# Causal mask of the row-maximum scores moved from TensorE products into a VectorE add-and-minimum, loop bodies written out

## What was changed

The mask product is left out, and the score product closes the bank by itself. The mask tile grows from 128 to 512 columns, zeros ahead of the triangle. On DVE `tensor_reduce` (maximum, negated) becomes `tensor_tensor_reduce`: it adds a slice of the mask, multiplies by -1, writes the result over the scores in PSUM, and takes the minimum into `nmax`. The loop over pairs 1 to 5 becomes written-out bodies for all pairs, on every engine.

```diff
@@ bodies @@
-    with eng.Fori(1, PAIRS - 2) as i:
+    for i in range(1, PAIRS):
         emit(i, range(ITEMS))
-    emit(PAIRS - 2, range(ITEMS))
-    emit(PAIRS - 1, range(ITEMS))
     emit(PAIRS, range(4))
@@ tiles @@
-        causal = sb("causal", [P, P], BF16)
+        causal = sb("causal", [P, S], BF16)
@@ scores_max, PE @@
-                        pe.matmul(dst[:, c0:c0 + w], QA[e][0:QK_ROWS, h % UNIT, qt * P:(qt + 1) * P],
-                                  KA[e][0:QK_ROWS, h % UNIT, 0:w], start=True, stop=False)
-                        last = pe.matmul(dst[:, c0 + w - P:c0 + w], identb[:, :], causal[:, :],
-                                         start=False, stop=True)
+                        last = pe.matmul(dst[:, c0:c0 + w], QA[e][0:QK_ROWS, h % UNIT, qt * P:(qt + 1) * P],
+                                         KA[e][0:QK_ROWS, h % UNIT, 0:w], start=True, stop=True)
@@ row_maxima, DVE @@
-                        ins = v.tensor_reduce(nmax[:, NT - 1 - r, h % H1:h % H1 + 1], for_max(i, x)[:, c0:c0 + w],
-                                              AX.X, ALU.max, negate=True)
+                        ins = v.tensor_tensor_reduce(for_max(i, x)[:, c0:c0 + w], for_max(i, x)[:, c0:c0 + w],
+                                                     causal[:, S - w:S], -1.0, -NEG, ALU.add, ALU.min,
+                                                     nmax[:, NT - 1 - r, h % H1:h % H1 + 1])
@@ constants @@
-        "causal": np.where(k > q, f(NEG), f(0)).astype(bf), ...
+        "causal": np.concatenate([np.zeros((P, S - P)), np.where(k > q, f(NEG), f(0))], 1).astype(bf), ...
```

More of the change, by code:

```diff
@@ L1458, in constants @@
         "ident": np.eye(P, dtype=f), "identb": np.eye(P, dtype=bf),
-        "causal": np.where(k > q, f(NEG), f(0)).astype(bf), "causal_t": np.where(q > k, f(NEG), f(0)).astype(bf),
+        "causal": np.concatenate([np.zeros((P, S - P)), np.where(k > q, f(NEG), f(0))], 1).astype(bf), "causal_t": np.where(q > k, f(NEG), f(0)).astype(bf),
         "band": np.where(np.stack(rows, 1), f(0), f(NEG)).astype(bf),
```

## The computation

```python
x = x + _L0_attn_ref(_layernorm(x), wq, wk, wv, wo)
x = x + _L0_ffn_ref(_layernorm(x), ...)     # two layers: local attention, 8 heads of 64, window 64, and a gated MLP

# in _L0_attn_ref, after the rotary embedding of q and k
scores = jnp.einsum('bhqd,bhkd->bhqk', q, k) / math.sqrt(hd)
causal_mask = jnp.triu(jnp.ones((S, S), dtype=bool), k=1)
scores = jnp.where(causal_mask, jnp.finfo(scores.dtype).min, scores)
pattern = jax.nn.softmax(scores, axis=-1)
head_out = jnp.einsum('bhqk,bhkd->bhqd', pattern, v)
```

## Baseline

| what | value |
|---|---|
| median of 3 runs | 2458.45 us |
| profiled execution, its own time | 2456.93 us |
| its span | 2455.1 us |
| PE busy | 2205.7 us (90%) |
| DVE busy | 1716.1 us (70%) |
| ScalarE (ACT) busy | 1555.5 us (63%) |
| GpSimd (POOL) busy | 1773.1 us (72%) |
| chain that ended last | PE 45%; DVE 17%; ACT 13%; issue 12%; POOL 11% |
| row maxima, L981 on DVE | 1024 instructions, 472.4 us, 486 ns each; idle before them 366.8 us |
| mask products for them, L591 on PE | 1024 instructions, 203.4 us busy, 224 ns each |
| DMA packets for instructions (queues 8 and 14) | 3.08 MB and 0.82 MB |

### Its profile

One profiled execution on the slowest core, in us unless ns is written; L12 is line 12 of the kernel. 1 busy time (PEld: TensorE's weight loads), 2 busy tenths in 40 slices (PEclk: granted clock), 3 DMA queues, 4 the chain that ended last, 5 costly groups with the idle time before them and its releaser, 6 DMA issues.

```text
span 2455.1 us, 58806 instructions
## 1 busy us (share of the span) xinstructions
PE 2205.7 (90%) x21760; PEld 1512.5 (62%) x21760; DVE 1716.1 (70%) x3608; ACT 1555.5 (63%) x2510; POOL 1773.1 (72%) x1615
## 2 busy tenths in 40 slices
PE   4888999999998999989999999999999999988786
PEld 1554666666666666666666666666666666665554
DVE  4666777777776777767777777776777777566663
ACT  1455666676676667657667567766666777665653
POOL 2116768797777778777687868778687877888993
PEclk9999999999999999999999999999999999999998
DMA  4222111121112112111221221121122121111010
GB/s 135 62 66 56 41 51 49 50 55 47 53 41 57 51 40 54 47 50 47 54 53 35 56 57 43 47 60 49 39 53 55 43 50 45 28 34 27 21 31 23
DMA packets 115634, 120.11 MB, mean 49 GB/s; under 512 B 32089, under 2 KB 88582, under 8 KB 115346
## 3 DMA queue, kind: packets, MB, share of 16 engines
q1 hardware_dynamic: 115346, 116.21, 18.3%
HBM read 56.12 MB, written 20.97 MB: 31 GB/s over the span
## 4 chain that ended last, share of the span: by engine, by line
PE 45%; DVE 17%; ACT 13%; issue 12%; POOL 11%; DMA 1%; SPq 1%; DVEq 0%; ACTq 0%; POOLq 0%
PE ps L556 6%; PE ps L649 5%; PE ps L738 5%; PE ps L832 4%; PE ps L589 4%; PE ps L604 3%; POOL inv L1411 3%; DVE nm L1022 3%; DVE nmax L981 3%; PE ps L716 3%; DVE ss L1032 3%; ACT PT L1193 3%; PE ps L569 2%; PE ps L814 2%; PE ps L823 2%
## 5 line engine op out<-in xcount | busy, mean ns | idle before, releaser
L981 DVE TENSOR_REDUCE nmax<-ps 128x1 f32<-128x512 f32 (+3 forms) x1024 | 472.4, 486 | 366.8 <-PE ps L591 365.3
L1411 POOL TENSOR_TENSOR inv<-ss,nhalf 128x16 f32<-128x16 f32 x128 | 378.2, 2955 | 409.1 <-DVE QN L1015 409.1
L1193 ACT ACTIVATE PT<-ps 128x512 f32<-128x512 f32 (+1 forms) x768 | 407.9, 534 | 364.6 <-PE ps L606 360.5
L589 PE MATMUL ps<-KA,QA 72*128 72x512 bf16 (+3 forms) x1024 | 292.1, 311 | 48.5 <-DVE nmax L981 42.8
L1400 POOL TENSOR_TENSOR RS<-RAW,rot 128x512 f32<-128x512 f32 x256 | 319.8, 1270 | 0.0
L1406 POOL TENSOR_TENSOR RC<-RC,RS 128x1024 f32<-128x1024 f32 x128 | 300.9, 2350 | 18.4
L1389 POOL TENSOR_TENSOR RC<-RAW,rot 128x1024 f32<-128x1024 f32 x128 | 310.9, 2429 | 0.0
L604 PE MATMUL ps<-QA,KA 75*128 75x512 bf16 (+3 forms) x1024 | 286.1, 305 | 8.5 <-ACT PT L1193 3.6
L1022 DVE TENSOR_REDUCE nm<-ps 128x8 f32<-128x1024 f32 x128 | 156.4, 1222 | 139.8 <-PE ps L738 139.8
L703 PE MATMUL ps<-wqkv,ZT 128*128 128x512 f32 x512 | 244.6, 601 | 0.0
L1252 ACT COPY V_odd<-ps 128x512 f32<-128x512 f32 x128 | 74.9, 586 | 235.4 <-PE ps L716 232.4
(11 more groups left out here) (123 smaller groups left out, 5341.5 us busy)
## 6 DMA issues: line engine op xcount, KB each, us to landing
V_even<-V_odd SPq DMA_DIRECT2D x256, 130.0 KB, 2.6
QA<-parts SPq DMA_DIRECT2D x192, 96.0 KB
KA<-parts SPq DMA_DIRECT2D x192, 96.0 KB
parts<-qkp SPq DMA_DIRECT2D x32, 384.0 KB, 4.5
X_next<-in_x SPq DMA_DIRECT2D x17, 256.0 KB, 3.6
X<-in_x SPq DMA_DIRECT2D x16, 256.0 KB, 3.1
x_kept<-X SPq DMA_DIRECT2D x16, 256.0 KB, 4.2
XR<-x_kept SPq DMA_DIRECT2D x32, 128.0 KB, 2.7
```

What stands on the lines that cost most here:

```text
L589: pe.matmul(dst[:, c0:c0 + w], QA[e][0:QK_ROWS, h % UNIT, qt * P:(qt + 1) * P], KA[e][0:QK_ROWS, h % UNIT, 0:w], start=True, stop=False)
L981: ins = v.tensor_reduce(nmax[:, NT - 1 - r, h % H1:h % H1 + 1], for_max(i, x)[:, c0:c0 + w], AX.X, ALU.max, negate=True)
L1193: a.activation(PT1[:, h % UNIT, c0:c0 + w], for_exp(i, x)[:, 0:w], ACT.Exp, scale=SCALE1).then_inc(exped.sem, 1)
L1411: g.tensor_tensor(inv[:, :], ss[:, :], nhalf[:, :], ALU.pow).then_inc(inv_ready.sem, 1)
```

## A guess before measuring

The prediction took PE, busy 90% of the span, as the main bound. From 2458 us it took 35 us for mask products, added 15 for the fused operation and took 28 for the loop: 2410 us; it predicted 2412 us, range 2365 to 2475.

## Measured

Change in run time: -1.2%.

With the change the kernel takes 2433.82 us, median of 4 runs (2431.54 to 2439.99), against 2461.7 us before (2457.97 to 2471.88). The ratio is 0.9882, with an interval of 0.9863 to 0.99: 28 us, or 1.2%, faster. (The kernel before has one execution more here than in the table ahead of the prediction, hence the other median.) The profiled execution took 2439.99 us, its span is 2438.2 us.

A forecast was written before the change was run, and what follows sets the result against it.

The forecast's parts named there:

- The loop costs about 6 us in each of five bodies: Loop over pairs 1 to 5: writing out the bodies saves some 6 us in each of five, 28 us.
- Registers and the jump: In the looped bodies: what the prediction named as costing some 6 us in each of five bodies.
- The bytes of instructions moved did not grow: Instruction fetch: a written-out body has its instructions fetched too, so nothing was added for that.
- 1024 mask products give back 61 us of PE's queue: Row-maxima scores on PE: dropping 1024 mask products at 0.06 us frees about 61 us, 35 us of them counted.
- The reading that DVE idles at the maxima for the mask product: DVE at the row maxima: busy only 70%, most of its idle time there a wait for PE's mask product.
- The fused operation costs 50 to 70 ns more: Row maxima on DVE: 1024 dearer instructions add 51 to 72 us; about a quarter, 15 us, counted as lost.
- Sum: Whole kernel: 2458 - 35 + 15 - 28 = 2410 us, from mask products, fused operation and bodies.
- The way to end slower: Fused operation on DVE some 250 ns dearer each: 256 us, 40% reaching the end, some 2495 us; slower given 0.17.

## Afterwards

### Why the prediction was right on the direction and had one term too large

The main cause of the 28 us is the loop. With the bodies written out and nothing else changed the kernel took 2434.4 us, as with the whole change (2433.8 us, from 2461.7 us). With everything written out but PE's own program, which kept its loop, it took 2466.3 us, no faster than before (ratio 1.0007). At a turn of its loop PE stood for 2.77 and 1.95 us, and its next products ran with the granted clock at 0.65 over 6.3 us. Between the profiled executions of the kernel before and of the one with only the bodies written out, the four stretches from one body to the next in which PE's loop turns account for 26 of 26.5 us, 5.7 to 7.3 us each.

The prediction was 2412 us, with a range of 2365 to 2475 us; the time, 2433.8 us, lies in it, and the gain was 28 us where the sum had 48. Its steps:

- *The loop costs about 6 us in each of five bodies, 28 us in all, read from one body in the loop against one outside it.* Right in size: bodies alone gave a ratio of 0.9899, 25 us, or 29 us by medians. But luck had a part in it: the two bodies compared took 292.6 and 283.7 us, which is 8.9 us and would make 44 us in five bodies; no reason was given for counting 6. The jump is taken four times in five bodies, not five, and cost 5.7 to 7.3 us each time. The mechanism was put more widely than it was shown. "Registers and the jump" were named; the jump of PE alone is enough for the whole cost, with two stops and the low clock behind them. The bytes of instructions moved did not grow, as supposed: 3.9 MB before, 3.5 MB after, and 3.6 MB with the bodies alone. The Trainium skill, page "Runtime: NRT & Kernel Launch", section "Instruction fetch mechanics", says that a taken branch whose target lies outside the window already fetched makes the engine wait for the fetch. The trace agrees: the stops stand at the four taken jumps and not where the last body leaves the loop, and with PE alone in the loop each of the eight stops has a packet of instructions, the first stop of a turn always lasting 1.20 to 1.23 us longer than its packet. No run changed the fetch by itself.
- *1024 mask products give back 61 us of PE's queue, and PE with its issue carries 57% of the chain, so 35 us reach the end.* This step failed, in its size. With the bodies written out, the product left out and nothing put in its place, the kernel took 2421.0 us against 2434.4 us, 13 us; by the ratios it is 13 us with the fused operation as well. A share of the chain is no exchange rate: the 57% were mostly other work of PE. The mask products themselves, added up over the whole chain of the kernel before, stand in it for 28 us, not 35, and PE freed early waits for the others. Its idle time before the score products, nearly all of it for the maximum on DVE, went from 48.5 to 77.1 us with the change. The reading that DVE idles at the maxima for the mask product was also too narrow: with the change DVE still stood there for 328 us, where it had stood for 367 us, now for the score product. The mask product had only been the last of what it waited for.
- *The fused operation costs 50 to 70 ns more, of which 15 us reach the end.* About right. Only 7 to 13 ns of it are in the main part at 256 to 512 columns (50 ns at 128); the read-out adds to the time until the maximum is there. For a head the three chunks took 0.69, 0.75 and 0.42 us on DVE before, and from start to the end of the last read-out 0.76, 0.86 and 0.49 us after: 0.25 us more for four operations, 62 ns each. At the end of the kernel that showed as 9 to 13 us, just clear of noise.
- *Sum.* The loop's 28 us were there; of 35 less 15 us for the mask's move nothing was, since the product was worth only 13 us and the fused operation cost 9 to 13. That these two cancel was measured. Why they do is argued from the rows: a head's four mask products occupy PE for 4 x 0.06 = 0.24 us between a score and its maximum, and the fused operation puts 0.25 us back on the same chain, in which the next score product waits for the maximum in the same bank.
- *The way to end slower was a fused operation of 250 ns more.* It did not come: no shape of it grew by more than the 141 ns of the read-out and some 50 ns. Its time was added up roughly, too: 2458 plus 102 less 63 us are 2497 us, not 2495.

What was tested and did not explain the draw: collisions of DVE with GpSimd. With a small DVE operation left out that bounds the sums of squares in the local attention, and with the bodies written out, the kernel with the mask on PE took 2396.4 us and the whole change 2394.6 us, equal within the noise. A kernel that does both, mask product and fused operation, took 2445.9 us, as the 13 us of the one and the 12 us of the other add up to. Where in it those 12 us lie stays open: its one profiled execution took 2433.8 us, the fastest of eight.

### What to carry to other kernels

A change that bundles a new operation with a change of loop form should be read as two, and the trace often holds the comparison already: here one body stood outside the loop both before and after and took 283.7 and 283.1 us. On PE, which was busy 90% of the span here, the hardware loop was dear at its turn, 5.7 to 7.3 us each, also by the clock that it lost there; writing out the program of the engine that is nearly always busy is the first thing to try. (Run here was the reverse, that engine alone in the loop, which lost the whole gain.) Where work moves from PE to DVE inside one handover, here score, maximum and next score in the same bank, look at the sum of both: price each in time until its semaphore, not in busy time and not by a share of the chain.

### What the runs showed of the hardware

A DVE operation of 128 x 16 in SBUF (TENSOR_SCALAR, float32) took 0.17 us with GpSimd idle and up to 1.23 or 3.46 us beside a running operation of GpSimd. Leaving 128 of them out, with the wait ahead of each, made the kernel 38 us faster. The Trainium skill, page "GPSIMD Engine Reference", section "Specifications", says that GpSimd's SBUF interfaces are shared with VectorE, with contention for some kinds of DVE instruction; the timelines agree, and add where DVE's operation ends: of the 128 in the whole change, 126 ended within 0.1 us of the end of an operation of GpSimd, mostly the running one. The 3.46 us from 816.22 us went past the end of the running one to the end of the second after it. An addition of two SBUF operands, 128 x 512, took 0.69 to 2.33 us in the same trace. The maxima, which read PSUM, showed no such spread: the plain ones took 680 to 694 ns at 512 columns.

The fused add and minimum with its accumulator is recorded as two instructions. Its first took 696 ns at 512 columns, though it writes 512 elements back to PSUM and reads a second operand, against 688 ns of the plain maximum; the read-out took 141 ns, and the next operation on DVE did not wait for it.

A taken jump in PE's loop showed as two stops of 1.8 to 2.9 us, each with a 16 KB packet of instructions on its queue, and a stretch of some 7 us at 1.2 GHz that began around the second stop, after PE had stood for most of 3 to 5 us. Going on into the next body without a jump showed none of these.
